# A two-block graph network: own banks and buffers for two of the last tails, and a new order of steps

**Profile.** One profiled execution on the slowest core, in us unless ns is written; L12 is line 12 of the kernel. 1 busy time (PEld: TensorE's weight loads), 2 busy tenths in 40 slices (PEclk: granted clock), 3 DMA queues, 4 the chain that ended last, 5 costly groups with the idle time before them and its releaser, 6 DMA issues.

```text
span 1076.2 us, 21784 instructions
## 1 busy us (share of the span) xinstructions
PE 1013.0 (94%) x7254; PEld 568.1 (53%) x7254; DVE 950.0 (88%) x2072; ACT 796.3 (74%) x1484; POOL 794.6 (74%) x712
## 2 busy tenths in 40 slices
PE   5898999999999999999999999999999999998856
PEld 2454555555555555555555555555555555554433
DVE  5889999999999999999999999999999999977732
ACT  3667778777877878778778777787787787876632
POOL 2344787778878777888788787888877888777654
PEclk9999999999999999999999999999999999999965
DMA  5443344235334424433433443343244333322200
GB/s 149 88 90 79 69 82 96 60 89 104 83 78 88 88 58 97 97 78 84 101 70 74 91 94 82 88 93 85 66 92 98 73 78 88 69 52 55 53 10 20
DMA packets 277976, 85.81 MB, mean 80 GB/s; under 512 B 209968, under 2 KB 277680, under 8 KB 277936
## 3 DMA queue, kind: packets, MB, share of 16 engines
q1 hardware_dynamic: 275936, 85.31, 35.6%
q10 hardware_dynamic: 2000, 0.01, 0.1%
HBM read 26.81 MB, written 8.39 MB: 33 GB/s over the span
## 4 chain that ended last, share of the span: by engine, by line
PE 64%; DVE 8%; ACT 7%; POOL 7%; DMA 6%; issue 6%; SPq 2%; POOLq 0%; ACTq 0%; DVEq 0%
PE b_g L942 34%; PE b_a L942 6%; PE b_p L1082 6%; PE b_q L942 5%; PE b_a L953 5%; DMA first_state_parts<-first_node_parts 3%; PE b_q L1052 2%; DMA node_parts<-state_parts 2%; ACT b_g L589 2%; SPq L368 2%; PE b_q L1035 2%; POOL state_parts L466 2%; POOL final_parts L466 1%; PE b_q L1023 1%; POOL adj_parts L523 1%
## 5 line engine op out<-in xcount | busy, mean ns | idle before, releaser
L942 PE MATMUL b_g<-state_parts,w_state 128*128 128x512 f16 x1152 | 313.6, 380 | 6.6 <-DVE reset_hn L763 6.4
L942 PE MATMUL b_g<-agg_parts,w_agg 128*128 128x512 f16 x960 | 249.3, 380 | 7.4 <-ACT agg_parts L579 7.1
L466 POOL TENSOR_TENSOR state_parts<-state,state_parts 128x512 f16<-128x512 f32 x128 | 148.4, 1159 | 62.3 <-ACT state_parts L601 62.2
L601 ACT ACTIVATE state_parts<-state 128x512 f16<-128x512 f32 x128 | 80.3, 628 | 148.0 <-DVE state L789 148.0
L492 POOL TENSOR_TENSOR active<-normed,sigm 128x512 f32<-128x512 f32 x128 | 163.0, 1274 | 18.1 <-ACT sigm L629 13.4
L942 PEld LDWEIGHTS b_g<-state_parts,w_state 128*128 128x128 f16 x1152 | 104.3, 98 | 119.9 <-DVE reset_hn L763 21.1
L496 POOL TENSOR_TENSOR active_parts<-active,active_parts 128x512 f16<-128x512 f32 x128 | 148.3, 1159 | 0.8 <-ACT active_parts L633 0.8
L942 PEld LDWEIGHTS b_g<-agg_parts,w_agg 128*128 128x128 f16 x960 | 91.2, 98 | 108.6 <-issue 5.5
L593 ACT ACTIVATE ncand<-npre,bih_in 128x512 f32<-128x512 f32 x160 | 114.8, 718 | 26.0 <-DVE npre L770 23.7
L942 PE MATMUL b_a<-agg_parts,w_agg 128*128 128x512 f16 x480 | 130.4, 381 | 0.0
L763 DVE SCALAR_TENSOR_TENSOR reset_hn<-b_g,hn_bias,rgate 128x512 f32<-128x512 f32 x160 | 119.5, 747 | 5.7 <-PE b_g L942 4.6
(11 more groups left out here) (117 smaller groups left out, 1741.5 us busy)
## 6 DMA issues: line engine op xcount, KB each, us to landing
xin<-in_x_dram SPq DMA_DIRECT2D x32, 256.0 KB, 3.1
adj_in<-in_adj_dram SPq DMA_DIRECT2D x32, 256.0 KB, 2.9
xres<-in_x_dram SPq DMA_DIRECT2D x32, 256.0 KB, 3.0
out_dram<-xout SPq DMA_DIRECT2D x32, 256.0 KB, 2.6
node_parts<-state_parts SPq DMA_TRANSPOSE x256, 2.4
w_in<-in_L_gnn_W_dram SPq DMA_DIRECT2D x2, 256.0 KB, 4.5
adjT_parts<-adj_parts SPq DMA_TRANSPOSE x32, 3.1
first_state_parts<-first_node_parts SPq DMA_TRANSPOSE x31, 3.1
```

The source lines that it names most:

```text
L466: pool.tensor_tensor(new[:, LO, :], state[s][:, :], new[:, HI, :], ALU.subtract).then_inc(h_lo[s], 1)
L942: ins = pe.matmul(out[:, :], w[:, wp, g * P:(g + 1) * P], parts[:, ap, :], start=(first and k == 0), stop=(last and k == len(which) - 1))
```

**Timings so far.**

| | before |
|---|---|
| median of 3 runs | 1080.25 us (1079.97 to 1082.92) |
| profiled execution, time / span | 1078.08 us / 1076.2 us |
| TensorE busy (matmul) | 1013.0 us, 94% |
| VectorE busy | 950.0 us, 88% |
| ScalarE busy | 796.3 us, 74% |
| GpSimd busy | 794.6 us, 74% |
| mean granted TensorE clock | 0.98 |

**Computes.**

```python
A = (adj != 0).astype(x.dtype)                    # _L0_gnn_ref, called on relu(layernorm(x))
h = x
for l in range(weight.shape[0]):                  # 5 layers
    m = jnp.einsum('bnd,de->bne', h, weight[l])
    agg = jnp.einsum('bij,bid->bjd', A, m)
    h = _gru_cell(agg, h, w_ih, w_hh, b_ih, b_hh)
return h * mask[..., None]
...
neighbor_sum = jnp.einsum('bnm,bmd->bnd', adjacency, x)   # _L1_gnn_ref, on relu(layernorm(x))
agg = epsilon * x + neighbor_sum
h = jnp.einsum('bnd,dh->bnh', agg, W1) + b1
h = jax.nn.silu(_rmsnorm(h, rms_weight))
out = jnp.einsum('bnh,hd->bnd', h, W2) + b2
return out
...
h = jnp.maximum(_layernorm(x, axis=-1), 0.0)
x = x + _L0_gnn_ref(h, adj, nodemask, L0_gnn_weight, ...)
h = jnp.maximum(_layernorm(x, axis=-1), 0.0)
x = x + _L1_gnn_ref(h, adj, L1_gnn_epsilon, ...)
return x
```

**Modification.** The tails of iterations 29 and 31 (COUNT-3 and COUNT-1) get a second set of semaphores, of banks (b_g[2] and b_a[2], those of the third stream) and of buffers; most of these are buffers of stream 2 or weight inputs that are no longer used by then. The four chunks of iterations 30 and 31 go to several banks in turn. In the last rounds a function `final_tails` sets when tails are issued: that of iteration 29 stands EARLY = 25 steps earlier in the order, that of iteration 31 stands LAG = 26 steps behind that of 30 instead of 65, and has a table of steps of its own, AT_LAST. The tables AT_LAYER and AT_TAIL, by which all iterations are ordered, have other numbers too. The product of the SiLU is written over `normed` instead of to a buffer `active`, and several semaphores are merged into counters (`tail_stage`, `pe_made`, `act_made`, `dve_made`).

```diff
+EARLY = 25
 AT_LAYER = dict(
-    hidden_r_hi=7, hidden_r_lo=9, agg_of_hi=12, agg_of_lo=12, input_r=17, input_n=20, hidden_n=21, gate_z=29,
-    agg_hi=9, sigmoid_r=14, sigmoid_z=24, tanh=23, state_hi=34,
-    agg_lo=12, reset=22, add_input=23, z_state=29, mix=30, new_state=31, edges=13,
-    state_lo=38,
-    flip_hi=18, flip_lo=25,
+    hidden_r_hi=6, hidden_r_lo=12, agg_of_hi=6, agg_of_lo=8, input_r=13, input_n=16, hidden_n=18, gate_z=23,
+    agg_hi=6, sigmoid_r=12, sigmoid_z=23, tanh=22, state_hi=31,
+    agg_lo=13, reset=24, add_input=25, z_state=34, mix=34, new_state=34, edges=30,
+    state_lo=32,
...
-    back=5, sums=29, gram=33, mean_sq=38, rows=44, chunk0=43, chunk1=52, chunk2=55, chunk3=67,
-    project0=68, project1=77, project2=78, project3=87,
-    spread1=9, spread0=24, relu1=20, sums_hi=25, copy_rows=42, sigmoid0=48, sigmoid1=49, sigmoid2=53, sigmoid3=65,
-    hi0=51, hi1=61, hi2=71, hi3=74, node_hi0=40,
-    x1=4, stats1=7, seen1=8, moments1=9, sums_lo=29, gram_prod=30,
-    mean_sq_read=38, norm0=47, norm1=50, norm2=52, norm3=62, out=89, stats0=12, seen0=20, moments0=23,
-    norm0_in=38, node_lo0=43,
-    silu0=55, silu1=56, silu2=63, silu3=67, x1_b2=34, pow1=13, pow_ms=40, pow0=37, lo0=57,
-    lo1=67, lo2=73, lo3=84, state0=61,
-    load_adj=13, load_res=0, load_x=47, store=125, flip_first=38,
-    add_eps=28, adj_hi=41, adj_lo=42, flip_adj=54, ln1_hi=20, ln1_lo=19,
-    product1=4, product2=7, product3=33, product4=36, turn_w1=23, make_gram=52,
-    w_agg_hi1=2, w_agg_hi2=14, w_agg_hi3=38, w_agg_hi4=44, w1T_copy=41, w1_hi=28, w2_hi=15,
-    w_agg_lo1=19, w_agg_lo2=21, w_agg_lo3=52, w_agg_lo4=64, edges1=7, edges2=16, columns=23,
-    mask_turn=41, gram_parts=52, w1_lo=54, w2_lo=51,
-    w1_rms=60, load_res0=16, load_x0=36,
+    back=0, sums=28, gram=34, mean_sq=36, rows=40, chunk0=39, chunk1=48, chunk2=55, chunk3=61,
+    project0=69, project1=74, project2=79, project3=86,
+    spread1=9, spread0=29, relu1=14, sums_hi=26, copy_rows=40, sigmoid0=45, sigmoid1=51, sigmoid2=57, sigmoid3=68,
+    hi0=54, hi1=62, hi2=70, hi3=77, node_hi0=43,
+    x1=8, stats1=11, seen1=12, moments1=13, sums_lo=35, gram_prod=38,
+    mean_sq_read=39, norm0=49, norm1=55, norm2=61, norm3=71, out=96, stats0=14, seen0=21, moments0=30,
+    norm0_in=39, node_lo0=51,
+    silu0=47, silu1=53, silu2=59, silu3=68, x1_b2=24, pow1=7, pow_ms=35, pow0=26, lo0=55,
+    lo1=65, lo2=72, lo3=80, state0=63,
+    load_adj=1, load_res=12, load_x=50, store=110, flip_first=47,
+    add_eps=30, adj_hi=38, adj_lo=42, flip_adj=27, ln1_hi=20, ln1_lo=19,
+    product1=1, product2=18, product3=26, product4=26, turn_w1=14, make_gram=40,
+    w_agg_hi1=9, w_agg_hi2=18, w_agg_hi3=24, w_agg_hi4=56, w1T_copy=13, w1_hi=16, w2_hi=57,
+    w_agg_lo1=28, w_agg_lo2=29, w_agg_lo3=46, w_agg_lo4=64, edges1=33, edges2=47, columns=21,
+    mask_turn=28, gram_parts=48, w1_lo=30, w2_lo=64,
+    w1_rms=40, load_res0=64, load_x0=62,
+)
+AT_LAST = dict(
+    back=1, sums=22, gram=38, mean_sq=39, rows=44, chunk0=41, chunk1=49, chunk2=51, chunk3=56, project0=95,
+    project1=111, project2=113, project3=124, spread1=0, relu1=2, sums_hi=27, copy_rows=49, sigmoid0=51, sigmoid1=61,
+    sigmoid2=77, sigmoid3=90, hi0=72, hi1=72, hi2=111, hi3=113, x1=6, stats1=6, seen1=6, moments1=7, sums_lo=39,
+    gram_prod=46, mean_sq_read=50, norm0=50, norm1=65, norm2=98, norm3=111, out=123, silu0=70, silu1=70, silu2=100,
+    silu3=123, x1_b2=19, pow1=1, pow_ms=41, lo0=76, lo1=77, lo2=124, lo3=129, load_res=52, store=111, ln1_hi=2,
+    ln1_lo=12,
...
+        x1, xres, x1_b2 = ([one("x1", [GRAPHS, D]), xin[last]], [one("xres", [GRAPHS, D]), w1T],
+                           [one("x1_b2", [GRAPHS, D]), w2_in])
+        ln_out = [one("ln_out0", [GRAPHS, D]), one("ln_out1", [GRAPHS, D]), adj_in[last]]
+        ln1_parts = pair("ln1_parts", [2, COLS], F16)
...
+        spare = [[rgate[last], reset_hn[last], npre[last], ncand[last]], [nmix[last], state0[last], w1_in, rms_w_rows],
+                 [state_parts[last], node_parts[last], node0_parts[last], state0_parts[last]]]
+        normed = [[one(f"normed{c}", [COLS]), spare[0][c]] for c in range(CHUNKS)]
+        sigm = [[one(f"sigm{c}", [COLS]), spare[1][c]] for c in range(CHUNKS)]
+        active_parts = [[one(f"active_parts{c}", [2, COLS], F16), spare[2][c]] for c in range(CHUNKS)]
...
+        tail_p, tail_q = [b_p, b_g[2]], [b_q, b_a[2]]
...
+                    if ending:
+                        final_tails(SPAN * i + GAP * j + t)
+                    else:
+                        if exists(*late):
+                            tail(*late, t + GAP, None)
+                        if exists(j, i - 1):
+                            tail(j, i - 1, t, None)
                     if isinstance(i, int) and i == 0 and j == 0:
...
+            def final_tails(at_t):
+                other = (2, FULL - 1), (1, FULL)
+                start = {(s, n): SPAN * (n + 1) + GAP * s for s, n in FINAL}
+                start[2, FULL - 1] -= EARLY
+                start[1, FULL] += LAG - GAP
+                for s, n in [x for x in FINAL if x not in other] + list(other):
+                    if 0 <= at_t - start[s, n] < 2 * GAP:
+                        tail(s, n, at_t - start[s, n], None)
...
+        FINAL = [(2, FULL - 2), (0, FULL - 1), (1, FULL - 1), (2, FULL - 1), (0, FULL), (1, FULL)]
+        def own_set(m):
+            return 1 if is_first(m, COUNT - 1) or is_first(m, COUNT - 3) else 0
+        def turn_in_set(m):
+            if is_first(m, COUNT - 1) or is_first(m, COUNT - 3):
+                return 0 if is_first(m, COUNT - 3) else 1
+            return COUNT - 3 if is_first(m, COUNT - 2) else m
+        def chunk_bank(m, c):
+            if is_first(m, COUNT - 1):
+                return (b_a[2], b_g[1], b_a[1], b_a[2])[c]
+            if is_first(m, COUNT - 2):
+                return (b_q, b_g[0], b_a[0], b_q)[c]
+            return tail_q[own_set(m)]
...
                     if is_first(m, 0):
-                        pe.wait_ge(gram_ready, 1)
-                    else:
-                        pe.wait_ge(normed_ready, CHUNKS * m)
+                        pe.wait_ge(dve_made, GRAM_READY)
+                    elif k == 0 or o > 0:
+                        pe.wait_ge(normed_ready[k], CHUNKS * o)
                     pe.wait_ge(h_hi[s], LAYERS * n + LAYERS)
                     pe.wait_ge(h_lo[s], LAYERS * n + LAYERS)
                     for g in range(GRAPHS):
                         for part in (HI, LO):
-                            ins = pe.matmul(b_q[:, g * P:(g + 1) * P], final_parts[s][:, part, g * P:(g + 1) * P],
+                            ins = pe.matmul(tail_q[k][:, g * P:(g + 1) * P], final_parts[s][:, part, g * P:(g + 1) * P],
                                             ident16[:, :], start=(part == HI), stop=(part == LO))
-                    ins.then_inc(back_done, 1)
-                if at(q, "sums"):
...
-                                pe.wait_ge(w1_ready, 1)
-                            pe.wait_ge(ms_ready, m + 1)
-                        else:
-                            pe.wait_ge(normed_ready, CHUNKS * m + c)
-                        gate(b_q, w1, c, sum_parts, ALL, True, True).then_inc(chunk_done, 1)
-                    if at(q, f"project{c}"):
+                                pe.wait_ge(dve_made, W1_READY)
+                            pe.wait_ge(ms_ready[k], o + 1)
+                        elif chunk_bank(m, c) is chunk_bank(m, c - 1):
+                            pe.wait_ge(normed_ready[k], CHUNKS * o + c)
+                        elif c == CHUNKS - 1:
+                            pe.wait_ge(normed_ready[k], CHUNKS * o + 1)
+                        gate(chunk_bank(m, c), w1, c, sum_parts[k], ALL, True, True).then_inc(chunk_done[k], 1)
+                    if in_tail(m, q, f"project{c}"):
...
-                        pool.tensor_tensor(active[c][:, :], normed[c][:, :], sigm[c][:, :], ALU.mult)\
-                            .then_inc(active_ready, 1)
+                        pool.tensor_tensor(normed[c][k][:, :], normed[c][k][:, :], sigm[c][k][:, :], ALU.mult)\
+                            .then_inc(active_ready[k], 1)
```

More of the change, by code:

```diff
@@ L12 @@
 HI, LO = 0, 1
+BACK, SUMS, GRAM, MS = 1, 2, 3, 4
 STATE_SCALE = 2.0 ** 5
@@ L184, in one, with pair @@
             return sb(name, [P] + shape, dt)
[L186 to L193, removed]
+        def pair(name, shape, dt=F32):
+            return [sb(f"{name}_{k}", [P] + shape, dt) for k in range(2)]
@@ L195, in gnn_pair_kernel @@
+        ln_stats = [one(f"ln_stats{k}", [GRAPHS, 6]) for k in range(3)]
+        ln_mean_var = [one(f"ln_mean_var{k}", [GRAPHS, 2]) for k in range(3)]
+        ln_var = [one(f"ln_var{k}", [GRAPHS]) for k in range(3)]
+        ln_rstd = [one(f"ln_rstd{k}", [GRAPHS]) for k in range(3)]
         adj_eps = one("adj_eps", [GRAPHS, N])
         adj_parts = one("adj_parts", [2, COLS], F16)
-        ln1_parts = one("ln1_parts", [2, COLS], F16)
```

(162 more changed lines are left out.)

297 lines of the change are left out of this document (111 added, 186 removed).

**Predicted.** TensorE bounds the middle (busy 198.61 of 200 us), so the room lies at the ends, a chain of tails. Terms -16 + 2.7 - 2 - 1, about -16, gave 1064 us, between 1056 and 1072.

**Outcome.** Faster: a run takes 1.5% less time than it did.

The changed kernel takes 1064.93 us (median of 4 runs, 1064.62 to 1065.47) against 1080.11 us before (one run more than ahead of the prediction, where the median was 1080.25): a ratio of 0.985 with a 95% interval of 0.9831 to 0.9869, or about 15 us less. The profiled execution took 1064.69 us with a span of 1062.9 us; the one of before (1078.08 us) lay 2 us under its median, so the two spans differ by 13.3 us only.

What follows compares the result with a forecast made beforehand.

Steps and rivals of the forecast that it cites:

- a last tail that starts 16 us earlier: Last tail's first product, held at 1042.28 by b_q, could with its own bank and buffers start at 26.3: -16 us.
- The start and the middle under the new order: First 100 us (6.3 us idle in 50 to 100) and the middle, TensorE nearly full: new step order counted at -1 us.
- The third-to-last tail's earlier place: Fills TensorE between 950 and 1000, where 6.7 us are idle; layers there lose about as much as they gain: zero.
- The shared engines and the chunk banks: Last two tails: GpSimd held by the tail before, up to 2.7 us given back; chunks on several banks, -2 us.
- their holes: Gaps in the tails' GpSimd passes (1.05 us before the second product); several chunk banks remove about 1 us per tail.
- the 1045.7 forecast for a tail by itself: Start of the last tail's GpSimd pass, 19.4 us after its first product; the tail before holds GpSimd until 1048.4.
- The strongest case against it: Candidate's hidden-state product waits 0.18 us for the sigmoid in each of 160 layers: 29 us, 1093 us; slower had chance 0.08.
- 33.9 us of tail: Last tail from its first product at 1042.3 to the span's end at 1076.2, taken as its need by itself.

**Why the prediction was right, and which terms were not.**

The forecast was 1064 us by way of a last tail that starts 16 us earlier; 1064.93 us was measured, and the mechanism is the one that was named. That the two agree within 1 us is in part luck: in the traces the spans differ by 13.3 us, 16.0 of earlier start less 2.7 of longer tail, where the forecast had about 16, and the rest of the 15.2 us between the medians is there because the traced execution of before lay 2 us under its median. The main cause of the gain: the last iteration's tail no longer waits until the tail before gives back its PSUM bank. In the trace its first product starts at 1026.29 us instead of 1042.28, 16.0 us earlier, right behind its own state, which is complete at the same time as before (1026.1 against 1026.3 us). With everything new but the sets, banks and order of the last tails, the kernel took 1084.4 us; with those of the last tail put back alone (and the several banks for the chunks of the last two tails), 1068.57 us. That is 15.8 us for the last tail.

Of the smaller terms several were off, and some of them cancelled:

- **The start and the middle under the new order, forecast at -1 us.** There the size was about right: the middle is the same (198.86 us busy of 200, before 198.61), and with the new order and all tails sharing one set the kernel is 0.8 us ahead of the one before at 928 us. What the forecast had no term for is the end: that kernel is 3.9 to 4.3 us slower in all (1084.4 against a median of 1080.5 in the same comparison, and 1080.1 beside the change), and the state of its last layers comes 4.3 us later. Whether all of it is the order, or part of it the merged semaphores and the reuse of `normed` that came with it, was not tried.
- **The third-to-last tail's earlier place, forecast at zero.** With its own set it is worth 3.6 us (1068.57 without the two, 1064.93 with them). The reason given was that the layers lose as much as they gain by it; in fact the last layers' state comes 3.3 us earlier with it. By the traces the reason is that tail's chunks, which wait for row norms: without its earlier place they stand among the last layers' products in TensorE's order (at 1010.70, 1012.83 and 1016.38 us, the last after a wait of 1.74 us), with it the last of them starts at 1005.64. Together with the loss at the end under the new order it comes to about zero: the sum was right here by cancellation.
- **The shared engines and the chunk banks, forecast at +2.7 and -2 us.** The last tail's pass of products and low parts on GpSimd was to wait up to 2.7 us for that of the tail before, and both were to lose their holes, 1 us each. From its first product to the end the last tail takes 36.6 us instead of 33.9, 2.7 us more and not 0.7. The step that failed is the place of the tail before, which the forecast had left where it was. Its pass on GpSimd starts at 1038.66 us; in the kernel before it started at 1035.81, 2.85 us earlier, as the row below shows. That tail is 1.1 us late at its layer norm (1022.75 instead of 1021.68 us) and 3.0 at its neighbour sums (1027.10 instead of 1024.12), which in TensorE's order now stand behind the last tail's first product at 1026.29: the two tails get into each other's way before GpSimd, too. The holes did close: that pass takes 10.4 us from its start to its end instead of 12.6, and the last tail's 9.4 instead of 10.5, together 3.3 us where the forecast had 2. But the last tail's pass begins only when GpSimd is free, at 1049.03 us, 3.3 us after the 1045.7 forecast for a tail by itself. The chunk banks were not undone by themselves, so their own share was not tried.
- **The strongest case against it**, a wait of 0.18 us for a sigmoid at each of 160 layers, did not come about: TensorE was as busy in the middle as before, and from 100 to 950 us it waited for that sigmoid once, for 0.7 us. (The forecast took the 0.18 us from the product at 1017.16 us of the kernel before; they stand in the row of its weight load, at 1017.00.)

The first product of the tail before on GpSimd, in the kernel before:

```profile
1035.81 1.26 POOL L492 TENSOR_TENSOR active<-normed,sigm 128x512 f32<-128x512 f32 x1 [3.44 <-ACT sigm L629]
```

What the prediction did not see is that the own bank only gives the last tail leave to start early. Every engine works through its instructions in the order of the steps, and an order made for tails that follow one another is a poor one for tails that overlap. With both own sets and the old order the kernel took 1080.89 us, no gain: the last layers' state came 8 us later than in the changed kernel, and the last tail took 44.6 us. With the old order and an own set for the last tail alone it took 1075.42 us, a third of the gain. And with all of the change but the last tail's own table of steps, 1071.44 us: its layer norm stood on VectorE and ScalarE behind instructions of the other tail that still waited for TensorE, and ran at 1039.24 instead of 1031.50 us. So of the 16 us of earlier start, 6.5 would have been lost without a matching order. The forecast took 33.9 us of tail for granted; that held within 2.7 us only thanks to that table.

The Trainium skill says (PSUM — Partial Sum Buffer, "Engine vs sequencer instructions") that the queues of ScalarE, VectorE and GpSimd are strictly first in, first out. The trace of the kernel without the last tail's own table agrees: the layer norm of the last tail had its last input at 1036.6 us and ran on ScalarE only at 1039.24, behind the other tail's row norms, which waited for TensorE until 1038.74.

**What to carry to other kernels.**

Where one tail of work waits for a shared buffer only, give the last ones a set of their own, from memory that nothing uses any more; what it can bring is read off as the time between the complete input and the first instruction (16 us here). Then set the order anew on every engine where the two now overlap, and measure both halves apart: here both sets with the old order gave nothing, and the rest of the change without the sets cost 4 us. Two terms of a sum that cancel are still two wrong terms: a right total is no proof of them.

**What the hardware showed.**

VectorE and GpSimd lengthened each other's instructions where both worked from SBUF alone. When the last tail's low parts were moved from GpSimd to VectorE (1064.87 us, no change), a subtraction of 128x512 with both inputs in SBUF took 0.68 us on VectorE where it began while GpSimd stood idle, and 1.76 and 1.52 us where it began during one of GpSimd's products; these took 1.64 and 1.71 us instead of 1.27. Each of the two long subtractions ended 0.55 us after the product in whose time it began (1056.00 after 1055.45, 1057.67 after 1057.12). VectorE's normalisations, with one input in PSUM, kept their 0.74 to 0.75 us beside GpSimd's instructions. The Trainium skill (SBUF — State Buffer, "SBUF: two separate sides") describes a port pair that these two engines hold by turns for whole instructions, for VectorE where it reads two SBUF inputs; the durations agree with that.

In the changed kernel TensorE's granted clock was 0.50 between 1026 and 1034 us, the lower level of 1.2 GHz, after it had stood idle for 5.70 us waiting for the last state, and 1.00 from 1040 to 1052 us; it rose in the stretch from 1034 to 1040 (0.64 on average), in which TensorE was busy 5.82 of 6 us. A chunk of three products took 1.46 us at the lower level and 0.82 at the higher, so with the overlap part of the last tails' products ran at full clock. Its mean over the ends was 0.66 from 1020 to 1040 us and 0.83 from there on, where before it was 0.64 and, from 1040 to 1060 us, 0.67. What share of the gain that is was not tried.
